# Four stacked sequence layers on one core: offsets of the slot schedule shortened by two

**Trace summary.** One profiled execution on the slowest core, in us unless ns is written; L12 is line 12 of the kernel. 1 busy time (PEld: TensorE's weight loads), 2 busy tenths in 40 slices (PEclk: granted clock), 3 DMA queues, 4 the chain that ended last, 5 costly groups with the idle time before them and its releaser, 6 DMA issues.

```text
span 850.8 us, 12087 instructions
## 1 busy us (share of the span) xinstructions
PE 797.3 (94%) x4332; PEld 467.1 (55%) x4332; DVE 635.9 (75%) x968; ACT 229.3 (27%) x592; POOL 358.6 (42%) x396
## 2 busy tenths in 40 slices
PE   4898899999999999999999999999999999988876
PEld 2465566665565656555565655565656555544322
DVE  8158898797979887888889797988888888772110
ACT  1432222332323233222222232323233222221111
POOL 3104564354545544455535354544444554442000
PEclk9999899999999999999999999999999999999988
DMA  8312111110111111101111110111111011000000
GB/s 327 122 37 84 29 25 25 26 25 26 44 32 38 38 39 38 32 19 50 26 51 25 38 37 26 38 38 26 38 26 26 26 25 38 13 1 13 1 13 12
DMA packets 20463, 33.90 MB, mean 40 GB/s; under 512 B 3378, under 2 KB 10546, under 8 KB 19762
## 3 DMA queue, kind: packets, MB, share of 16 engines
q1 hardware_dynamic: 20404, 33.13, 14.4%
HBM read 12.14 MB, written 4.19 MB: 19 GB/s over the span
## 4 chain that ended last, share of the span: by engine, by line
PE 73%; DVE 16%; issue 6%; ACT 4%; DMA 0%; DVEq 0%; POOL 0%; POOLq 0%; SPq 0%; ACTq 0%
PE ps_lstm L710 12%; PE ps_lstm L717 11%; PE ps_rnn L678 7%; PE ps_rnn L685 5%; DVE prod L569 4%; PE ps_o L738 4%; PE ps_o L739 3%; PE ps_o L740 3%; PE ps_k L738 3%; PE ps_k L739 3%; PE ps_k L740 3%; PE ps_q L739 3%; PE ps_q L740 3%; PE ps_q L738 3%; PE ps_att L769 2%
## 5 line engine op out<-in xcount | busy, mean ns | idle before, releaser
L295 POOL TENSOR_TENSOR mix<-mix 128x512 f32<-128x512 f32 x64 | 83.2, 1300 | 255.6 <-DVE mix L553 255.6
L717 PE MATMUL ps_lstm<-lstm_wh,h 128*64 128x512 f32 x512 | 133.5, 594 | 0.0
L710 PE MATMUL ps_lstm<-lstm_wx,X 128*64 128x512 f32 x512 | 127.9, 621 | 0.0
L569 DVE TENSOR_TENSOR prod<-ps_q,key 128x1536 f32<-128x1536 f32 (+1 forms) x80 | 113.0, 1429 | 11.7 <-PE ps_q L740 11.7
L340 ACT ACTIVATE rows<-ps_rnn 128x256 f32<-128x256 f32 (+1 forms) x80 | 30.5, 381 | 331.9 <-PE ps_rnn L685 331.8
L504 DVE SCALAR_TENSOR_TENSOR gates<-gates,cell 128x128 f32<-128x128 f32 x64 | 21.9, 342 | 127.8 <-ACT gates L356 127.8
L549 DVE TENSOR_TENSOR mix<-ps_w,key 128x1536 f32<-128x1536 f32 (+1 forms) x80 | 113.3, 1432 | 1.3 <-DVE ps_w L537 0.2
L576 DVE TENSOR_REDUCE score<-prod 128x24 f32<-128x1536 f32 x64 | 112.2, 1753 | 2.2
L678 PE MATMUL ps_rnn<-rnn_w,X 128*64 128x256 f32 x512 | 91.0, 402 | 0.0
L300 POOL TENSOR_TENSOR att<-mix 128x512 f32<-128x512 f32 x64 | 81.6, 1275 | 10.8 <-POOL mix L296 10.5
L685 PE MATMUL ps_rnn<-rnn_w,hid 128*64 128x256 f32 x512 | 86.0, 387 | 0.0
(11 more groups left out here) (116 smaller groups left out, 1406.6 us busy)
## 6 DMA issues: line engine op xcount, KB each, us to landing
key<-key SPq DMA_DIRECT2D x128, 128.0 KB, 2.3
out<-X SPq DMA_DIRECT2D x16, 256.0 KB, 2.5
X<-x_in SPq DMA_DIRECT2D x8, 256.0 KB, 3.2
rnn_w<-rnn_in SPq DMA_DIRECT2D x2, 512.0 KB, 8.7
key<-wk_in SPq DMA_DIRECT2D x1, 1024.0 KB, 6.3
key<-wq_in SPq DMA_DIRECT2D x1, 1024.0 KB, 8.7
mix<-wv_in SPq DMA_DIRECT2D x1, 1024.0 KB, 10.3
X<-wo_in SPq DMA_DIRECT2D x1, 1024.0 KB, 12.0
```

The costliest lines, as they stand in the source:

```text
L295: nc.gpsimd.tensor_tensor(mix[:, 0], mix[:, 0], mix[:, 1], ALU.add).then_inc(mix_pair, 1)
L569: last = nc.vector.tensor_tensor(prod[:, j:j + n], ps_q[:].unsqueeze(1).broadcast_to([P, n, HALF]), key[:, h, a:a + n], ALU.mult)
L710: nc.tensor.matmul(ps_lstm[half * N:(half + 1) * N], X[:, k, columns(t)], lstm_wx[:, k, half], start=False, stop=False, skip_group_check=True)
L717: last = nc.tensor.matmul(ps_lstm[half * N:(half + 1) * N], h2[:, k], lstm_wh[:, k, half], start=False, stop=(k == KT - 1), skip_group_che ...
```

**Starting point.**

| what | before |
|---|---|
| time, median of 3 | 852.71 us (851.29 to 854.39) |
| profiled execution: time, span | 852.61 us, 850.8 us |
| TensorE busy | 797.3 us, 94% |
| VectorE busy | 635.9 us, 75% |
| GpSimd busy | 358.6 us, 42% |
| ScalarE busy | 229.3 us, 27% |
| chain that ended last | TensorE 73%, VectorE 16%, issue 6% |

**Reference program.**

```python
x = x + rnn(x, cond, L0)          # h = tanh(h @ Wh + x_t @ Wx + b)
q, k = x @ WQ + bq, x @ WK + bk   # 16 heads of 64
K = [cond key, k[t-1], k[t], k[t+1]]
V = [cond value, k[t-1], k[t], k[t+1]]
x = x + softmax(q . K / 8) V @ WO + bo
x = x + lstm(x, cond, L2)         # a = x_t @ Wx + h @ Wh + b; i, f, o, g of 256 each
x = x + rnn(x, cond, L3)
```

**Patch.** Scores of a unit are made in the slot in which the keys of the next pair are made (offset 4 for 5), with everything behind them one slot earlier. The output projection of a chunk starts in the slot in which its last units are transposed (9 for 11, where the move of the scores alone would give 10), and what lies behind it comes two slots earlier. The program has 78 slots for 80. On VectorE the low part of the transposed attention (`split_att`) is taken ahead of the products with the queries; on TensorE the output projection is issued behind the input products of the next slot.

```diff
-SCORES = 5
-MIX = 7
-TURN = 8
-FOLD = 8
-OUT = 11
-LSTM_X = 13
-LSTM = 14
-RNN3 = 16
+SCORES = 4
+MIX = 6
+TURN = 7
+FOLD = 7
+OUT = 9
+LSTM_X = 11
+LSTM = 12
+RNN3 = 14
 SLOTS = T + RNN3
...
                 if t is not None:
                     add_lstm(t)
+                u = step_of(slot, TURN)
+                if u is not None:
+                    split_att(u)
                 u = step_of(slot, SCORES)
                 if u is not None:
                     products(u)
                     sum_products(u)
                     if u % 2 == 1:
                         shift_scores(u // 2)
-                u = step_of(slot, TURN)
-                if u is not None:
-                    split_att(u)
...
                 if t is not None:
                     turn_lstm(t)
+                if slot + 1 < SLOTS:
+                    rnn_inputs(slot + 1)
+                u = step_of(slot, LSTM_X)
+                if u is not None:
+                    lstm_inputs(u)
                 c, h = divmod(slot - OUT, CHUNK)
                 if 0 <= c < CHUNKS and h < 2:
                     project_out(c, h)
-                if slot + 1 < SLOTS:
-                    rnn_inputs(slot + 1)
-                u = step_of(slot, LSTM_X)
-                if u is not None:
-                    lstm_inputs(u)
```

More of the change, by code:

```diff
@@ L837, in _ @@
                     turn_lstm(t)
-                c, h = divmod(slot - OUT, CHUNK)
-                if 0 <= c < CHUNKS and h < 2:
-                    project_out(c, h)
                 if slot + 1 < SLOTS:
@@ L845, in _ @@
                     lstm_inputs(u)
+                c, h = divmod(slot - OUT, CHUNK)
+                if 0 <= c < CHUNKS and h < 2:
+                    project_out(c, h)
 def kernel(x, cond_1024, L0_cond_Wx, L0_cond_Wh, L0_cond_b, L1_cond_WQ_w, L1_cond_WQ_b, L1_cond_WK_w,
```

**Outcome.** Run time went up by 0.69%.

| what | before | after |
|---|---|---|
| time, median | 852.71 us | 858.41 us (857.64 to 859.93) |
| ratio to before, 95% interval | 1 | 1.0069 [1.0053, 1.0085] |
| span of the profiled execution | 850.8 us | 858.1 us |
| TensorE busy | 797.3 us | 800.9 us |
| VectorE busy | 635.9 us | 618.2 us |

A forecast was written before the change was run, and what follows sets the result against it. TensorE was taken to bound the middle (busy 98.34 of 100 us), with nothing gained there; at the edges 2 us, 1.5 us and 2 to 3 us made about 6 us, so 846.5 us, range 841.0 to 852.5.

The forecast's parts named there:

- no cost in the middle: Full slots, 400 to 500 us: TensorE-bound, no work removed, so no gain; the new order costs nothing, all slacks positive, under 2 us.
- VectorE's work is only reordered: Middle slots, VectorE: the attention's low part can go before the products without waiting, ending near 419.7; no cost.
- The order on TensorE was taken as free: Middle slots: with both input products ahead, the projection asks for the low part near 420.5, 0.8 us after it ends.
- About 6 us from the edges: Ramp and end: 2 us for one end slot, 1.5 us for the projection's slower clock, 2 to 3 us for two ramp slots.
- The keys land ahead of the products: Middle slot: keys issued at 415.85 land 2.3 us later, at 418.2, ahead of the products at 418.90.
- The strongest rival: Some 50 full slots: late keys or low part cost 0.25 us each, 12 us less 6 gained: 859 us; chance of slower 0.12.

**Why the prediction was wrong.**

The forecast was 846.5 us, in a range up to 852.5 us: a gain of about 6 us from the two slots, and no cost in the middle. Measured were 858.41 us, 5.7 us more than before.

**The main cause.** The two slots saved are worth about 16 us: with the last four offsets put back, 80 slots and all else of the change, the kernel took 874.05 us for 858.41. Two costs that the forecast put at nothing outweigh them. The scores one slot earlier, with the mix, the transposes and the new order on VectorE, but with the projection and all behind it as before, took 866.93 us, 15.2 more than the kernel before; the output projection behind the input products, alone, took 860.51 us, 8.8 more. 15.2 + 8.8 - 15.6 = 8.4 us, where 5.7 were measured; the rest is in how the parts act on each other and in the spread of the runs. One such effect is in the traces: with the four offsets put back TensorE stood 3.6 us in slot 10 for the input of the keys, with the whole change not at all, so a part of the 16 us is that wait.

**"VectorE's work is only reordered": the step that failed first.** The prediction followed one stretch of work, the low part of the attention, which now goes ahead of the products of queries and keys (the scores), and found that it waits for nothing. It did not ask what stands behind these products: the low part of the input of the next keys, without which TensorE can't start the keys of the next slot. With the scores one slot earlier, the products wait for the transfer of keys that are made in the same slot, and that low part waits behind the products. At the start, where slots are short, VectorE stood 2.69 us for the transfer and TensorE 2.85 us for the low part (0.31 us before). Behind that idle time the granted clock was at the lower of its two levels (0.50 over the keys and queries of that slot), with products 0.42 us apart for 0.23: slot 6 took 15.17 us for 10.00. In the middle no transfer was late; the products, their sums and the shift, which stand ahead of the low part, held it back without one: TensorE's wait for it in 150 to 650 us rose from 5.6 to 7.6 us, and the even slots without a projection grew from 10.63 to 10.79 us. One edit shows it: with that low part taken ahead of the products, and nothing else changed, TensorE did not wait for it in these places, slot 6 took 9.43 us, those even slots 9.84 us, and the kernel 835.64 us. Not all of these 22.8 us were lost by the change, since the kernel before had such waits too (10.63 and not 9.84 us in the even slots, 10.36 and not 6.35 us in slot 8). The edit was not run on the kernel before, so how they divide is open.

**The order on TensorE was taken as free: the second step that failed.** The prediction asked only if the data of the projection would be there in time behind the input products. They were: its products waited 1.0 us for them in the whole run, its weight loads 5.3 us in six places. What it left out is what the change of neighbours costs. The input products have tiles with 64 columns of weights, the projection tiles with 128. Behind the LSTM's input products the projection's first weight load began only after 0.81 us of idle time of the loader, with its data ready; inside the projection the next load started 0.12 us ahead of its product. A change of the type of the numbers is not needed for this: the transposes of the hidden state, plain fp32 like the products ahead of them but 128 wide, have the same 0.8 us ahead of their load (35.7 us in 44 places in 150 to 650 us of the kernel before), while the projection behind a 128-wide fp32 transpose started 0.03 us after it. The Trainium skill says of such a change under TensorEngine Tiling (Array Packing), Key Properties: "Changing tiling mode (not just tile) drains the TensorE". The traces agree in so far as the load did not run ahead there (0.81 us of idle time of the loader) and the next product started later, 0.53 us behind the last input products where 0.42 us is the distance without a change. What it costs TensorE is this 0.1 us at each of the two changes. The projection moved alone made each of its slots 0.31 us longer (12.98 for 12.66); put between the two input products, where the width changes anyway, 0.1 us; and a pair of width changes taken out of these slots, with the same products, made each 0.25 us shorter and the kernel 7.6 us faster (844.11 for 851.75). The 0.1 us of the place between the input products is not a change of width, mostly: bias rows start 0.11 us behind a transpose, where the projection started 0.03 us behind it.

**"About 6 us from the edges": the right sign, too small.** It summed the idle time of the thin slots and a share for their slow clock. But idle time of TensorE in windows is not what a slot less is worth: in the tail the recurrence of the LSTM sets the slot, 8.5 us at full clock and 10.15 us in its last slots (granted clock 0.84 in 800 to 820 us), where TensorE stood 1.97 us for the gates in each. That a slot less takes out a whole one of these fits the 15.6 us that the two slots cost when they were given back; the forecast had 6.

**"The keys land ahead of the products": right in full slots, wrong at the start.** It was read in a slot of 13 us. In 150 to 650 us VectorE stood no longer than 1.0 us in all ahead of its products; in the first 100 us it stood 10.3 us for transfers. In the kernel before it had stood 11.2 us there for the queries, so it is not the length of its wait that costs, but what is written behind it.

**The way to a loss.** The strongest rival that the prediction named, the keys or the attention's low part late by 0.25 us in every full slot, gave 859 us, and 858.41 came, but by other means: neither was late there. That the numbers meet is luck.

**What to carry to other kernels.**

When a stage is moved into an earlier slot of an engine that works in order, look at what is written behind the instruction that may now wait, and put what another engine needs next ahead of it. When products are reordered on TensorE, count the places where the width of the weight tiles changes; here a pair of them, there and back, cost about 0.2 to 0.25 us. Read margins in the shortest slot, not in a typical one, and compare slot lengths, since the busy share hides both a slow clock and slow starts.

**What the runs showed of the hardware.**

Inside the projection the weight loads of TensorE ran ahead of the products (its second load 0.12 us), but not where the tile went from 64 to 128 columns: behind 512-column fp32 products the loader was idle for 0.8 us, ahead of 44 transposes of the hidden state (before) and 20 projections (after) in 150 to 650 us. The idle time of the loader is not the loss: the products started about 0.1 us late at each change of the width. Idle time of 2.85 us in a thin stretch was followed by products at little more than half the rate (0.42 for 0.23 us apart, granted clock 0.50) for the rest of the keys and queries of that slot; so the wait cost about as much again as it lasted: 5.2 us in all for a wait that grew by 2.5 us. And one VectorE instruction of 0.42 us in the wrong place was worth more than two slots of the schedule: 22.8 us for 15.6.
